# A mixture of eight experts: from all experts on all tokens to sorted tiles of 128 slots

## The edit

`route` and `experts` become one stage, `mixture`. Each token has two (token, expert) pairs, 2,048 in all. They are ranked by expert with counts made on TensorE (a triangular matrix and a matrix of ones against the one-hot choices) and get slots in 23 tiles of 128, each tile of one expert; 23 is the largest number of such tiles that any choice can need. Matmuls with one-hot matrices then turn the map round: for each slot the row of its token, the row where its result goes, and its weight. The normalised tokens are written to a buffer in HBM; GpSimd gathers the 128 rows of a tile with an indirect DMA and scatters the 128 result rows with another. The results are read back, two per token, and added to the residual. Tokens are now on the partitions: the token tile is the stationary operand of gate and up (six matmuls of 448 columns), the activations take four transposes, and down takes four matmuls of 256 and four of 128 columns. Register values on TensorE, one per tile, choose the expert's weights. The last slab of down weights is padded with zeros, so there are four slabs for each expert. The softmax over all experts becomes a formula for the two chosen ones.

```diff
+CHOICES = 2
+SLOT_TILES = (CHOICES * TOK - E) // P + E
+SLABS = -(-HID // P)
+LAST = HID - P
...
+            pool.memset(k.dn_raw[0:P - HID % P, :, SLABS - 1, :], 0.0).then_inc(k.dn_zero, 1)
...
+def split_pair(pool, k, g):
+    pair = slice(2 * g, 2 * g + 2)
+    pool.wait_ge(k.raw_in, (g + 1) * 96)
+    pool.wait_ge(k.dn_zero, 1)
+    gu_raw = k.gu_raw[:, :, :, :].rearrange("p e a m -> p (e a m)")
+    gu_hi, gu_lo = (w[:, pair, :, :].rearrange("p e a m -> p (e a m)") for w in (k.gu_hi, k.gu_lo))
+    dn_raw = k.dn_raw[:, :, :, :].rearrange("p e s d -> p (e s) d")
+    dn_hi, dn_lo = (k.dn[:, pair, :, a, :].rearrange("p e s d -> p (e s) d") for a in range(2))
+    pool.tensor_scalar(dn_hi, dn_raw, 1.0, 1.0, ALU.mult, ALU.mult)
+    pool.tensor_scalar(gu_hi, gu_raw, 1.0, 1.0, ALU.mult, ALU.mult).then_inc(k.hi_made, 1)
+    pool.wait_ge(k.hi_made, g + 1)
+    pool.tensor_tensor(gu_lo, gu_raw, f(gu_hi), ALU.subtract)
+    pool.tensor_tensor(dn_lo, dn_raw, f(dn_hi), ALU.subtract).then_inc(k.split_s, 1)
...
+        RING = 4
+        TURNS = 3
+        h_rows = nc.dram_tensor("h_rows", (TOK, D), F32).ap()
+        y_rows = nc.dram_tensor("y_rows", (CHOICES * TOK + P, D), F32).ap()
...
+        banks = [bank(f"mix_bank{i}") for i in range(8)]
+        aoT_bank, att_bank, h2T_bank = banks[2:4], banks[4:6], banks[2:4]
+        logit_bank = banks[6][:, 0:TT * E].rearrange("p (t e) -> p t e", e=E)
+        queue_bank = banks[7][:, 0:(TT + 1) * E].rearrange("p (t e) -> p t e", e=E)
+        row_bank, share_bank = banks[0][:, 0:SLOT_TILES], banks[1][:, 0:SLOT_TILES]
+        y_bank, hT_bank, g_bank, u_bank, aT_bank = banks[0], banks[1], banks[2:4], banks[4:6], banks[6:8]
...
+        @block.sync
+        def _(sp):
+            sp.dma_start(k.slots[:, :], dram["slot_consts"]).then_inc(slots_in, 16)
+            for i in range(2):
+                sp.wait_ge(route_dve, H2_DVE + i)
+                sp.dma_start(tiles_in(h_rows)[:, 4 * i:4 * i + 4, :], h2[:, 4 * i:4 * i + 4, :]).then_inc(h_out, 16)
+            sp.wait_ge(scattered, 16 * SLOT_TILES)
+            for c in range(CH):
+                for j in range(CHOICES):
+                    sp.dma_start(y_in[:, j, 4 * c:4 * c + 4, :], tiles_in(y_rows[j * TOK:(j + 1) * TOK, :])[:, 4 * c:4 * c + 4, :])\
+                        .then_inc(y_back[c], 16)
+            for c in range(CH):
+                sp.wait_ge(res_s, c + 1)
+                sp.dma_start(in_tiles(out)[:, 4 * c:4 * c + 4, :], res[:, 4 * c:4 * c + 4, :]).then_inc(out_s, 16)
+            sp.wait_ge(out_s, CH * 16)
 
         @block.tensor
         def _(pe):
...
+            pe.wait_ge(slots_in, 16)
+            pe.wait_ge(route_dve, CHOSEN_DVE)
+            pe.matmul(queue_bank, slot_const(k, "earlier"), chosen[:, :, :], start=True, stop=False)
+            for t in range(TT):
+                last = pe.matmul(queue_bank[:, t + 1:TT + 1, :], slot_const(k, "ones"),
+                                 chosen[:, t:t + 1, :].broadcast_to([P, TT - t, E]), start=False, stop=t == TT - 1)
+            last.then_inc(route_ps, 1)
+            ROWS = CHOICES * TT
+            pe.wait_ge(route_dve, ROW_DVE)
+            for n in range(ROWS):
+                if n % 4 == 0:
+                    pe.wait_ge(route_dve, LANE_DVE + n // 4)
+                last = pe.matmul(row_bank, in_lane[:, n, :], row_in[:, n, :], start=n == 0, stop=n == ROWS - 1)
+            last.then_inc(route_ps, 1)
+            pe.wait_ge(route_dve, SHARE_DVE)
+            for n in range(ROWS):
+                last = pe.matmul(share_bank, in_lane[:, n, :], share_in[:, n, :], start=n == 0, stop=n == ROWS - 1)
+            last.then_inc(route_ps, 1)
+            pe.wait_ge(route_dve, EXPERT_DVE)
+            experts = [pe.value_load(expert[0:1, i:i + 1], min_val=0, max_val=E - 1) for i in range(SLOT_TILES)]
+            def turn_rows(i):
+                pe.wait_ge(gathered[i % RING], 16 * (i // RING + 1))
+                if i == 0:
+                    pe.wait_ge(route_act, SHARE_ACT)
+                else:
+                    pe.wait_ge(hT_lo_s, i)
+                pe.transpose(hT_bank[:, 0:P], h_row[:, i % RING, :], k.ident[:, :]).then_inc(hT_ps, 1)
+            def gate_up(i):
+                pe.wait_ge(hT_lo_s, i + 1)
+                if i >= 2:
+                    pe.wait_ge(mul_s, i - 1)
+                for which, (out, done) in enumerate(((g_bank[i % 2], gate_ps), (u_bank[i % 2], up_ps))):
+                    for m, (x, w) in enumerate(((hT_hi, k.gu_hi), (hT_hi, k.gu_lo), (hT_lo, k.gu_hi))):
+                        last = pe.matmul(out[:, 0:HID], x[:, i % TURNS, :],
+                                         w[:, bass.ds(experts[i], 1), which, :].rearrange("p e m -> p (e m)"),
+                                         start=m == 0, stop=m == 2)
+                    last.then_inc(done, 1)
+            def turn_act(i):
+                pe.wait_ge(mul_s, i + 1)
+                if i >= 2:
+                    pe.wait_ge(aT_lo_s, i - 1)
+                for s in range(SLABS):
+                    first = min(s * P, LAST)
+                    last = pe.transpose(aT_bank[i % 2][:, s * P:(s + 1) * P], act_f[:, i % 2, first:first + P], k.ident[:, :])
+                last.then_inc(aT_ps, 1)
+            def down(i):
+                pe.wait_ge(aT_lo_s, i + 1)
+                if i >= 1:
+                    pe.wait_ge(y_row_s, i)
+                for s in range(SLABS):
+                    both = k.dn[:, bass.ds(experts[i], 1), s, :, :].rearrange("p e a d -> p (e a d)")
+                    high = k.dn[:, bass.ds(experts[i], 1), s, 0, :].rearrange("p e d -> p (e d)")
+                    pe.matmul(y_bank[:, 0:2 * D], aT_hi[:, i % 2, s, :], both, start=s == 0, stop=False)
+                    last = pe.matmul(y_bank[:, 0:D], aT_lo[:, i % 2, s, :], high, start=False, stop=s == SLABS - 1)
+                last.then_inc(down_ps, 1)
+            turn_rows(0)
+            turn_rows(1)
+            for i in range(SLOT_TILES + 2):
+                if i < SLOT_TILES:
+                    gate_up(i)
+                if 1 <= i <= SLOT_TILES:
+                    turn_act(i - 1)
+                if i + 2 < SLOT_TILES:
+                    turn_rows(i + 2)
+                if i >= 2:
+                    down(i - 2)
...
+            def rows_head(i):
+                act.wait_ge(hT_ps, i + 1)
+                if i >= TURNS:
+                    act.wait_ge(up_ps, i - TURNS + 1)
+                act.activation(hT_hi[:, i % TURNS, :], hT_bank[:, 0:P], ACT.Copy).then_inc(hT_hi_s, 1)
+            def silu(i):
+                act.wait_ge(gate_ps, i + 1)
+                if i >= 2:
+                    act.wait_ge(mul_s, i - 1)
+                act.activation(gate[:, i % 2, :], g_bank[i % 2][:, 0:HID], ACT.Silu).then_inc(silu_s, 1)
+            def act_head(i):
+                act.wait_ge(aT_ps, i + 1)
+                if i >= 2:
+                    act.wait_ge(down_ps, i - 1)
+                act.activation(aT_hi[:, i % 2, :, :], aT_bank[i % 2][:, :].rearrange("p (s n) -> p s n", n=P), ACT.Copy).then_inc(aT_hi_s, 1)
+            rows_head(0)
+            rows_head(1)
+            for i in range(SLOT_TILES + 1):
+                if i < SLOT_TILES:
+                    silu(i)
+                if i >= 1:
+                    act_head(i - 1)
+                if i + 2 < SLOT_TILES:
+                    rows_head(i + 2)
...
+            def gather(i):
+                if i >= RING:
+                    pool.wait_ge(hT_ps, i - RING + 1)
+                pool.indirect_dma_start(h_row[:, i % RING, :], None, h_rows, bass.IndirectOffsetOnAxis(h_at[:, i:i + 1], 0))\
+                    .then_inc(gathered[i % RING], 16)
+            def scatter(i):
+                pool.wait_ge(y_row_s, i + 1)
+                if i >= 1:
+                    pool.wait_ge(scattered, 16 * i)
+                pool.indirect_dma_start(y_rows, bass.IndirectOffsetOnAxis(y_at[:, i:i + 1], 0), y_row[:, i % RING, :], None)\
+                    .then_inc(scattered, 16)
+            pool.wait_ge(h_out, 32)
+            pool.wait_ge(route_dve, H_AT_DVE)
+            for i in range(RING):
+                gather(i)
+            for i in range(-2, SLOT_TILES + 2):
+                if i + 2 + RING < SLOT_TILES:
+                    gather(i + 2 + RING)
+                if i >= 2:
+                    scatter(i - 2)
...
+            dve.wait_ge(route_ps, QUEUE_PS)
+            link(dve.tensor_tensor(more[:, :, :], queue_bank[:, TT, :].unsqueeze(2).broadcast_to([P, E, E]),
+                                   slot_const(k, "filled").unsqueeze(1).broadcast_to([P, E, E]), ALU.is_gt))
+            link(dve.tensor_reduce(n_tiles[:, :], more[:, :, :], AX_X, ALU.add))
+            link(dve.tensor_tensor(before[:, :, :], slot_const(k, "lower").rearrange("p (e n) -> p e n", n=E),
+                                   n_tiles[:, :].unsqueeze(1).broadcast_to([P, E, E]), ALU.mult))
```

(112 more changed lines are left out.)

340 lines of the change are left out of this document (104 added, 236 removed).

## The program it belongs to

```python
h = rmsnorm(x, ln2_w)
probs = softmax(h @ router_w)                       # 8 experts
topv, topi = top_k(probs, 2)
topv = topv / sum(topv)
weights = sum(one_hot(topi, 8) * topv[..., None])   # six of eight are zero
gate = einsum('bsd,edm->bsem', h, w_gate)           # hidden width m = 448
up = einsum('bsd,edm->bsem', h, w_up)
act = silu(gate) * up * weights[..., None]
x = x + einsum('bsem,emd->bsd', act, w_down)        # and the residual around the whole block
```

## Baseline

| | us |
|---|---|
| median of 3 runs (640.6 to 643.5) | 641.8 |
| profiled execution, its own time | 644.23 |
| its span | 642.4 |
| TensorE busy in the span | 564.4 (88%) |
| VectorE busy | 492.9 (77%) |
| ScalarE busy | 420.5 (65%) |
| GpSimd busy | 327.2 (51%) |
| TensorE busy in 520 to 580 us, all inside `experts` | 59.66 |
| VectorE busy in the same 60 us | 56.22 |
| GpSimd busy after 510 us | 0.0 |
| a 512 KB load of `ctx_raw`, issue to landing | 3.8 |

### Its profile

One profiled execution on the slowest core, in us unless ns is written; L12 is line 12 of the kernel. 1 busy time (PEld: TensorE's weight loads), 2 busy tenths in 40 slices (PEclk: granted clock), 3 DMA queues, 4 the chain that ended last, 5 costly groups with the idle time before them and its releaser, 6 DMA issues. The chain is left out here.

```text
span 642.4 us, 11040 instructions
## 1 busy us (share of the span) xinstructions
PE 564.4 (88%) x3364; PEld 437.0 (68%) x3364; DVE 492.9 (77%) x1037; ACT 420.5 (65%) x1030; POOL 327.2 (51%) x609
## 2 busy tenths in 40 slices
PE   4799889999999898998988558999886699999996
PEld 3467668777777676776866456666555678888885
DVE  4848877887878686978689437898883589999994
ACT  4448767867678766777677427888873355666652
POOL 0517966776677865777766656376963100000000
PEclk9789999999999998999999957999998599999998
DMA  8200010000100000000000020002220000000001
GB/s 297 60 1 2 2 33 2 1 2 2 34 0 2 2 1 0 2 2 2 2 1 2 1 94 1 2 2 87 86 87 2 0 1 1 1 2 1 1 0 34
DMA packets 12186, 13.64 MB, mean 21 GB/s; under 512 B 2144, under 2 KB 10336, under 8 KB 12128
## 3 DMA queue, kind: packets, MB, share of 16 engines
q1 hardware_dynamic: 11664, 12.87, 6.3%
q10 hardware_dynamic: 464, 0.07, 0.1%
HBM read 12.41 MB, written 0.52 MB: 20 GB/s over the span
## 5 line engine op out<-in xcount | busy, mean ns | idle before, releaser
L1166 POOL TENSOR_SCALAR attn_probs<-attn_probs,rinv 128x512 f32<-128x512 f32 x128 | 90.8, 722 | 20.4 <-DVE rinv L1023 20.3
L858 ACT ACTIVATE attn_probs<-bank,bias 128x512 f32<-128x512 f32 x128 | 87.3, 687 | 15.3 <-DVE bias L1016 15.3
L1032 DVE TENSOR_TENSOR pT_lo<-bank,pT_hi 128x512 fp32r<-128x512 f32 x128 | 86.7, 680 | 6.6 <-ACT pT_hi L876 5.0
L688 PE MATMUL bank<-ident,attn_probs 128*128 128x128 f32 x512 | 77.9, 281 | 14.3 <-POOL attn_probs L1166 11.3
L1008 DVE TENSOR_REDUCE neg_max<-bank 128x1 f32<-128x512 f32 x128 | 83.9, 677 | 3.2 <-PE bank L671 3.2
L688 PEld LDWEIGHTS bank<-ident,attn_probs 128*128 128x128 f32 x512 | 55.5, 141 | 41.7 <-POOL attn_probs L1166 25.4
L876 ACT ACTIVATE pT_hi<-bank 128x512 fp32r<-128x512 f32 x128 | 74.2, 595 | 8.8 <-PE bank L688 7.9
L720 PE MATMUL bank<-pT_hi,vals 128*128 128x256 f32 x256 | 65.7, 289 | 2.8 <-DVE pT_lo L1032 2.0
L2008 ACT ACTIVATE act_hi<-act_f 128x512 fp32r<-128x512 f32 x56 | 35.4, 633 | 43.3 <-DVE act_f L2049 43.3
L720 PE MATMUL bank<-pT_lo,vals 128*128 128x256 f32 x256 | 63.6, 282 | 0.0
L720 PEld LDWEIGHTS bank<-pT_hi,vals 128*128 128x128 f32 x256 | 48.4, 189 | 5.4 <-DVE pT_lo L1032 2.6
(11 more groups left out here) (303 smaller groups left out, 1586.8 us busy)
## 6 DMA issues: line engine op xcount, KB each, us to landing
ctx_raw<-in_ctx_T SPq DMA_DIRECT2D x4, 512.0 KB, 3.8
gu_raw<-in_L_ffn_w_gate SPq DMA_DIRECT2D x4, 448.0 KB, 3.5
gu_raw<-in_L_ffn_w_up SPq DMA_DIRECT2D x4, 448.0 KB, 4.4
dn_raw<-in_L_ffn_w_down SPq DMA_DIRECT2D x4, 448.0 KB, 5.3
wkv_raw<-in_L_xattn_Wkv SPq DMA_DIRECT2D x3, 512.0 KB, 9.0
wkv_raw<-in_L_xattn_Wkv SPq DMA_DIRECT2D x2, 256.0 KB, 6.8
wq_raw<-in_L_xattn_Wq SPq DMA_DIRECT2D x1, 512.0 KB, 7.1
wqT_raw<-in_wq_T SPq DMA_DIRECT2D x1, 512.0 KB, 8.2
```

Of the source, the lines that this page charges most:

```text
L688: last = pe.transpose(t_bank[half][:, j * N + t * P:j * N + (t + 1) * P], probs[:, g % 2, i, t, kt * P:(kt + 1) * P], k.ident[:, :])
L858: act.activation(probs[:, g % 2, i, t, :], score_bank(G, i)[:, :], ACT.Exp, bias=bias[:, t, h:h + 1], scale=X_SCALE, accum_out=row_sum[:, ...
L1032: dve.tensor_tensor(pT_lo[:, i, 2 * half:2 * half + 2, :], t_bank[half][:, :].rearrange("p (j n) -> p j n", j=2), f(pT_hi[:, i, 2 * half:2 ...
L1166: pool.tensor_scalar(probs[:, g % 2, i, t, :], probs[:, g % 2, i, t, :], rinv[:, t, h:h + 1], 1.0, ALU.mult, ALU.mult).then_inc(p_norm_s, 1)
```

## Measured

Faster: a run takes 1.1% less time than it did.

The changed kernel takes 634.25 us (median of 4 runs, 633.55 to 635.97) against 641.2 us for the kernel before in the same session; the ratio is 0.9891, with a 95% interval of 0.9855 to 0.9927. It is 7 us faster where 22 were forecast: the time lies in the range of 598 to 652, but the gain is a third of the forecast one. The profiled execution's span is 631.8 us.

What follows compares the result with a forecast made beforehand. TensorE was taken to set the time before the change; afterwards, coupling between engines was to hold a tile at 3.6 us. First gate matmul 522, loop 83, filling and draining 4, end 11: 620 us, range 598 to 652.

Steps and rivals of the forecast that it cites:

- the first gate matmul at 522 us: Entry to the experts: after a serial routing chain from the logits, this matmul starts 5 to 6 us later than before.
- its list: Serial chain after the logits: choices, counts, about a dozen VectorE steps, sixteen map-turning matmuls, register loads, first gather.
- the end, 11 us: After the loop: last scatter, read-back, two additions and store take about 11 us instead of 8.
- The strongest way to a slower kernel: Expert loop: GpSimd's descriptor work and chained scatters set 5 us or more a tile, about 652 us; break-even near 4.6.
- the pace of a tile, 3.6 us: Expert loop: estimated time for each of 23 tiles, thus 83 us, against 118 us before.
- The column count: TensorE's work on a tile: 1.2 us gate and up, 0.7 down, 0.55 for five transposes, about 2.5 us.
- loop, filling and draining: Expert stretch: 83 us for 23 tiles, plus 4 us to fill and drain the three-stage loop.
- The weight rows: Ahead of the experts: the 10 us of weight rows, from 506.1 to 516.3 us, go.
- attention keeps its time: Ahead of the change: the attention stages should keep their time.

## Looking back

### Why the forecast gain came out three times too large

**The measured outcome.** The mixture's matmul stretch fell from 117.9 to 69.2 us, a gain of 48.7 us. A longer entry took 22.8 us of it (16.4 to 39.2 us from logits to first gate matmul), a longer end 15.5 us (8.0 to 23.5 us after the last down matmul), and 2.8 us went between attention and logits. What is left, 7.6 us, is within 0.7 us the difference of the medians (641.2 and 634.25). The two profiled spans differ by 3 us more, since attention ended 3.0 us later in the profiled execution of before. The main cause of the small gain is that two serial costs outside the matmuls stand on the path: with the 23 register loads moved into the loop the kernel took 623.0 us, with scatters that don't wait for each other 622.5, and with both 611.1, which is 23 us less than the changed kernel. The forecast was 620.

**The step that failed: the first gate matmul at 522 us, 22 us after the logits.** It came after 39.2 us. The forecast named register loads and the sixteen map matmuls in its list but gave them no size of their own. Two costs were missing. The loads of the 23 expert numbers cost 0.64 us each on TensorE's queue: made twice, the kernel took 15.3 us longer, and the gap before the first tile grew from 11.2 to 26.0 us. And there are two sets of sixteen map matmuls, 7.0 us each at the lower clock level (granted 0.50), where the forecast counted one. They are not simply added: with the two sets merged into one, and the loads in place, the kernel took 634.5 us, no less than before, since 4 us of the loads had run beside the second set; with loads moved and scatters free, merging saved 5.2 us (611.1 to 605.9), 3.6 of them between logits and first gate matmul. With both costs gone that stretch took 24.5 us, close to the 22 of the forecast. The Trainium skill, "DMA: Bandwidth & Descriptors", section "Latency and other measured facts", gives a `tensor_load` a floor of about 600 ns and does not say for which engine or memory. The loads here, from SBUF into TensorE's registers, stand 0.64 us apart with their bounds check, which is near this, but without it 0.36 us apart, less than the page's figure.

**The second wrong size: the end, 11 us.** It took 23.5 us. The forecast let only the last scatter stand behind the last tile. In fact the chain of scatters, 3.0 us a link, was slower than TensorE's 2.69 us a tile, fell behind through the whole loop, and had four scatters left to send when TensorE had finished; the last went out at 619.4 us, 11.2 us after the last down matmul. The rest of the end, 12.4 us, is near what was forecast. Without the chain the last scatter goes out 0.7 us after the last down matmul and the kernel takes 622.5 us. The strongest way to a slower kernel, scatters that set the pace at 5 us or more, was right in kind and wrong in size. The Trainium skill, same page, section "Anatomy of one DMA — SWDGE (gpsimd) path", fits a transfer issued by GpSimd at 2.0 us plus bytes over 436 GB/s; for the 64 KB of a tile this is an estimate of 2.15 us. The trace agrees for most: the median of the scatters is 2.3 us from the start of the issue to the landing, the slowest 3.7.

**What made up for part of it: the pace of a tile, 3.6 us.** The column count had given 2.5 us and the margin of 1.1 us for coupling through banks, registers and GpSimd was not needed. TensorE keeps 2.69 us in all of the runs with loads bounded, as long as no wait for a scatter holds it up; constants in place of registers left it at 2.69. So 69.2 us stand against the 87 forecast for loop, filling and draining. That the measured time comes within 2.3% of the forecast is luck: entry and end were 29.7 us too short, the loop 17.8 us too long. The three tiles that hold only spare slots cost 7.9 us (598.0 us with 20 tiles against 605.9 with 23).

**What held, and what only seemed to.** The weight rows are gone, TensorE sets the pace of the loop up to 590 us, where waits for scatters begin, and attention keeps its time. The logits come at 500 us as forecast, but only because attention ended 3.0 us sooner in that execution; the stretch ahead of them is 2.8 us longer, which the forecast put at nothing. Four instructions of VectorE there take 3.14 us in place of 1.14, beside new work of GpSimd and a store.

**Rivals that fell.** The gap before the first tile is not the first gather: with constants in place of the loaded expert numbers it vanishes (622.96 us) and the gathers are the same. The low clock of the routing is no easy gain: 34 dummy matmuls brought it to 0.99 for a while and left the time at 606.7 us against 605.9. Two queues for the read-back changed nothing either (607.1 us).

**Best version.** With loads inside the loop, one set of map matmuls and free scatters the kernel takes 605.9 us, 0.9465 of the kernel before (0.9435 to 0.9495). What stays open: what makes some links in the chain of scatters 1 to 2 us longer (each has a packet of the instruction queue beside it, but not every such packet has a long link); whether the 14 assertions a tile, which appear in the loop when the bounds of the register values are not given at the load (the kernel then takes 629.9 us), are what makes a tile 2.9 us; and which of its neighbours slows VectorE ahead of the logits.

### What to carry to other kernels

When a dense stage is replaced by a sorted one, price the serial entry and exit as carefully as the loop: here the loop gained 49 us and they took 38 back, and 3 more went in the stretch ahead of the logits. Loads of register values cost 0.64 us each here on the queue that makes them, and they were free when each stood behind matmuls already queued; a wait for the landing of every scatter turned a 1 us issue into a 3 us link. Check that two profiled executions agree in the stages that the change leaves alone before their spans are compared: here they differed by 3 us, against a gain of 7. When a removed cost saves nothing, look for another one that ran beside it before dropping the idea: take both away.

### What the runs showed of the hardware that was not expected

- A one-hot float32 matmul of 128 by 128 took the same time with 23 and with 46 columns: 7.0 us for the 32 recorded passes either way, 0.22 us a pass at the clock level of 1.2 GHz.
- A register load with its bounds check (TENSOR_LOAD 0.30 us, a register operation 0.15, an assertion 0.02) took 0.64 us of TensorE's queue, and vanished altogether behind six matmuls of 448 columns. Without bounds at the load it took 0.36 us, and 14 assertions for each tile appeared in the loop.
- Scatters were issued down to 1.6 us apart, although one takes 2.24 us to land (the last two at 606.47 and 608.09 us, the last landing at 610.33): they overlap.
- Every link of 3.9 us or more in the chain of scatters, eleven in all, has a 16 KB packet of the instruction queue beside it; eight such packets beside other links did no harm (3.0 to 3.1 us). The cause is not shown.
- Four VectorE instructions of 128x128 took 3.14 us beside GpSimd's additions of 128x1024 and a store, and 1.14 us without them; which of the two slows them is not shown.
- TensorE's clock can be granted in full, 0.99, after dummy work and fall back to 0.50 within 10 us, in a stretch where the engine had idle gaps.
